# mLSTM phase rebuilt with a lag of one step, and the key part of its decay logarithm added by TensorE in PSUM

### What does this kernel compute?

```python
log_f = jax.nn.log_sigmoid(fg)
cs = concatenate([zeros((1, 1)), cumsum(log_f, axis=0)], axis=0)
log_d = where(tri(s), (cs - cs.T)[1:, 1:] + ig.T, neg)       # s = 64, per sequence and head
m = max(log_d, axis=-1, keepdims=True)
d = exp(log_d - m)
c = q @ (k.T / sqrt(dh)) * d                                   # 4 heads, dh = 32
n = maximum(sum(c, axis=-1, keepdims=True), exp(-m))
h = c / (n + eps) @ v                                          # then a per-head rms norm, x = x + h
```

### What was edited?

The mLSTM phase is written anew, with three sets of context buffers and with all of the work of a group from its sums to its output in one step. The context in row form is loaded by DMA straight into its padded place, and not copied by GpSimd. The block-diagonal queries and their four narrow copies are gone: the scores are 32 matmuls, one for each tile, head and sequence. The running maximum is taken on 32 rows for each sequence and spread by TensorE with a constant selector (`pick`). The key part u, before added by VectorE, is added by a matmul of the identity with u broadcast, in the same PSUM bank, and ScalarE takes the exponential from PSUM. The input norm is applied by ScalarE and no more by VectorE. The PSUM banks are assigned anew, and `run` has fewer mLSTM steps.

```diff
@@ mlstm @@
+        def sums(g):
+            pe.wait_ge(s_logf, g + 1)
+            if g == 0:
+                pe.wait_ge(w["q"], N)
+            wait(pe, s_floor, g)
+            pe.matmul(ps_small[:, C0:C0 + 2 * GH].rearrange("p (n x) -> p n x", n=2), c("tri"),
+                      logf[:, 0:GH].unsqueeze(1).broadcast_to([P, 2, GH]), start=True, stop=True,
+                      skip_group_check=True)
+            for s in range(2):
+                out = ps_small[heads(s), U0:U0 + SEQ]
+                pe.matmul(out, igate[rows(s), :], c("ident")[rows(s), rows(s)], start=False, stop=False,
+                          skip_group_check=True)
+                mm = pe.matmul(out, logf[rows(s), :], c("tri")[rows(s), rows(s)], start=False, stop=True,
+                               skip_group_check=True)
+            mm.then_inc(s_uT, 1)
+
+        def negm(g):
+            pe.wait_ge(s_u, g + 1)
+            pe.wait_ge(s_scan, g + 1)
+            for s in range(2):
+                mm = pe.matmul(ps_small[rows(s), M0:M0 + GH], umaxT[heads(s), :], pick[heads(s), :, s * SEQ],
+                               start=False, stop=True, skip_group_check=True)
+            mm.then_inc(s_neg, 1)
+
+        def decay_logs(g, b):
+            pe.wait_ge(s_scan, g + 1)
+            if g == 0:
+                pe.wait_ge(w["v"], N)
+                pe.wait_ge(w["k"], N)
+                pe.wait_ge(s_pick, 16)
+            pe.wait_ge(s_u, g + 1)
+            wait(pe, s_decay, 2 * g + b - 1)
+            pe.matmul(ps_decay[b], t["ident16"][:], t["keyquery16"][:], start=True, stop=False,
+                      skip_group_check=True)
+            pe.matmul(ps_decay[b].rearrange("p (x t) -> p x t", t=SEQ), c("ident"),
+                      u[:, 8 * b:8 * b + 8].unsqueeze(2).broadcast_to([P, 8, SEQ]), start=False, stop=False,
+                      skip_group_check=True)
+            for n in range(8):
+                mm = pe.matmul(ps_decay[b][:, n * SEQ:(n + 1) * SEQ], pick[:, 8 * b + n, :], umaxT[:],
+                               start=False, stop=True, skip_group_check=True)
+            mm.then_inc(s_mbc, 1)
+
+        def scores(g):
+            if g == 0:
+                pe.wait_ge(w["masked"], N)
+                pe.wait_ge(w["pv"], WIN * N)
+                pe.wait_ge(w["res"], N)
+            wait(pe, s_weight, 2 * g)
+            wait(pe, s_ho, g)
+            for j in range(GT):
                 for hd in range(MH):
                     for s in range(2):
-                        at = (j % 2) * MH * (MHD + 1) + hd * (MHD + 1)
-                        mm = pe.matmul(ps_score[s * SEQ:(s + 1) * SEQ, j // 2, at:at + MHD + 1],
-                                       weight[s * SEQ:(s + 1) * SEQ, j * MH + hd, :],
-                                       ctxpad[s * SEQ:(s + 1) * SEQ, par, j, hd, :], start=True, stop=True)
+                        at = slice(j * P + s * SEQ, j * P + (s + 1) * SEQ)
+                        mm = pe.matmul(ps_score[hd // 2][rows(s), hd % 2, j * SEQ:(j + 1) * SEQ],
+                                       ctxT[heads(hd), g % NB, at], qT[heads(hd), g % 2, at],
+                                       start=True, stop=True, skip_group_check=True)
+            mm.then_inc(s_st, 1)
+
+        def output(g):
+            pe.wait_ge(s_weight, 2 * (g + 1))
+            pe.wait_ge(s_ctx[g % NB], GT * loaded(g))
+            for j in range(GT):
+                for hd in range(MH):
+                    for s in range(2):
+                        at = (hd % 2 * GT + j) * (MHD + 1)
+                        mm = pe.matmul(ps_out[rows(s), hd // 2, at:at + MHD + 1],
+                                       weight[rows(s), hd * GT + j, :], ctxpad[rows(s), g % NB, j, hd, :],
+                                       start=True, stop=True)
             mm.then_inc(s_av, 1)
 
         def step(i):
...
+            if live(i, 1, N):
+                sums(i - 1)
+                decay_logs(i - 1, 0)
+                negm(i - 1)
+                decay_logs(i - 1, 1)
+            if live(i, 0, N):
+                turn(i)
+            if live(i, 1, N):
+                scores(i - 1)
+            if live(i, 0, N):
+                gates(i)
+            if live(i, 1, N):
+                output(i - 1)
...
     def vector(dve):
+        def outputs(g):
+            out = ps_out[:, :, 0:8 * (MHD + 1)].rearrange("p b (x d) -> p b x d", d=MHD + 1)
+            halves = lambda a: a.rearrange("p (b x) -> p b x", b=2)
+            dve.wait_ge(s_av, g + 1)
+            dve.wait_ge(s_feps, g + 1)
+            dve.scalar_tensor_tensor(out=halves(norm[:]), in0=out[:, :, :, MHD], scalar=1e-6, in1=halves(floor_eps[:]),
+                                     op0=ALU.add, op1=ALU.max).then_inc(s_norm, 1)
+            dve.wait_ge(s_norm, g + 1)
+            dve.reciprocal(inv[:], norm[:]).then_inc(s_inv, 1)
+            dve.wait_ge(s_inv, g + 1)
+            wait(dve, s_hsq, g)
+            wait(dve, s_hr, g)
+            dve.tensor_tensor(ho[:].rearrange("p (b x) d -> p b x d", b=2), out[:, :, :, 0:MHD],
+                              halves(inv[:]).unsqueeze(3).broadcast_to([P, 2, 8, MHD]), ALU.mult).then_inc(s_ho, 1)
+
+        def running_max(g):
+            dve.wait_ge(s_uT, g + 1)
+            wait(dve, s_mbc, 2 * g)
+            wait(dve, s_neg, g)
+            dve.tensor_tensor_scan(umaxT[:], c("seqstart")[0:2 * MHD, 0:SEQ], ps_small[0:2 * MHD, U0:U0 + SEQ], 0.0,
+                                   ALU.add, ALU.max).then_inc(s_scan, 1)
+
+        def key_part(g):
+            dve.wait_ge(s_igate, g + 1)
+            dve.wait_ge(s_uT, g + 1)
+            wait(dve, s_mbc, 2 * g)
+            dve.tensor_tensor(u[:], igate[:, 0:GH], ps_small[:, C0:C0 + GH], ALU.add).then_inc(s_u, 1)
+
...
+        def weights(g, b):
+            dve.wait_ge(s_decay, 2 * g + b + 1)
+            dve.wait_ge(s_st, g + 1)
+            wait(dve, s_av, g)
+            dve.scalar_tensor_tensor(out=weight[:, b * 8:(b + 1) * 8, :].rearrange("p (h x) t -> p h (x t)", h=2),
+                                     in0=ps_score[b], scalar=float(MHD) ** -0.5,
+                                     in1=decay[:, b * 8:(b + 1) * 8, :].rearrange("p (h x) t -> p h (x t)", h=2),
+                                     op0=ALU.mult, op1=ALU.mult).then_inc(s_weight, 1)
+
...
         def step(i):
...
             if live(i, 0, N):
+                input_stats(i)
+            if live(i, 1, N):
+                input_gate(i - 1)
+                log_forget(i - 1)
+            if live(i, 2, N):
+                outputs(i - 2)
+            if live(i, 1, N):
+                key_part(i - 1)
+                running_max(i - 1)
+            if live(i, 3, N):
+                output_stats(i - 3)
+            if live(i, 2, N):
+                mean_squares(i - 2)
+                normed(i - 2)
+            if live(i, 1, N):
+                weights(i - 1, 0)
+                weights(i - 1, 1)
...
@@ scalar: the new order of a step @@
+            if live(i, 1, N):
+                forget(i - 1)
+            if live(i, 2, N):
+                lower_bound(i - 2)
             if live(i, 0, N):
                 norm_rstd(act, nm, eps, i)
+                input_norm(i)
+            if live(i, 2, N):
+                squares(i - 2)
+            if live(i, 3, N):
+                norm_rstd(act, ny, eps, i - 3)
+            if live(i, 1, N):
+                decays(i - 1, 0)
+            if live(i, 2, N):
+                head_rms(i - 2)
+            if live(i, 0, N):
+                turned(i)
+            if live(i, 1, N):
+                decays(i - 1, 1)
+            if live(i, 3, N):
+                output_norm(i - 3)
...
@@ gpsimd @@
-            if live(i, 2, N):
-                g = i - 2
-                wait(pool, s_mbc, 2 * g)
-                pool.wait_ge(s_mlo, g + 1)
-                for part, out in ((umax_r[:].bitcast(F32), spread_hi), (umax_lo[:], spread_lo)):
-                    pool.tensor_tensor(out[:], c("negfold").unsqueeze(1).broadcast_to([P, GH, SEQ]),
-                                       part.unsqueeze(2).broadcast_to([P, GH, SEQ]), ALU.mult).then_inc(s_spread, 1)
-            if live(i, 4, N):
-                g = i - 4
-                pool.wait_ge(s_hr, g + 1)
-                pool.tensor_tensor(group_rows(X, g), group_rows(X, g),
-                                   hr[:].rearrange("p (j h) d -> p j (h d)", j=GT), ALU.add).then_inc(s_x, 1)
-            if live(i, 2, N):
-                g = i - 2
-                pool.wait_ge(s_ctx[par], ctx_count(g))
-                wait(pool, s_av, 2 * (g - 1))
-                pool.tensor_scalar(ctxpad[:, par, :, :, 0:MHD],
-                                   ctx_in[:, par, :, :].rearrange("p j (h d) -> p j h d", d=MHD),
-                                   1.0, None, ALU.mult).then_inc(s_pad, 1)
...
@@ -1438,28 +1454,19 @@
 
 def run(window, mlstm, causal, ffn):
 
-    for i in range(8):
+    for i in range(10):
         window(i)
```

(158 more changed lines are left out.)

353 lines of the change are left out of this document (75 added, 278 removed).

### What does the profiler show before the change?

The page is one execution under the profiler, slowest core; times in us unless marked ns, Lnnn a source line. Parts: engine busy times, 40 slices in busy tenths (PEclk is TensorE's granted clock), DMA queues, the critical chain, the costliest instruction groups (busy, mean ns, idle before and its releaser), DMA issues.

```text
span 943.6 us, 22113 instructions
## 1 busy us (share of the span) xinstructions
PE 823.7 (87%) x8288; PEld 617.2 (65%) x8288; DVE 725.7 (77%) x1592; ACT 490.7 (52%) x1156; POOL 569.1 (60%) x430
## 2 busy tenths in 40 slices
PE   4788966878875789999999879999999999995997
PEld 1344434656644567777787767877787878874885
DVE  4588784576756878888888749869888888884795
ACT  3435321445734566666666544456666666662542
POOL 4277653577454657777777624547777777763341
PEclk9899985676767799999999979999999999997999
DMA  9000000010200000000000000000000000000011
GB/s 290 1 1 0 1 12 0 27 42 24 83 1 0 2 2 1 3 1 3 2 2 2 2 2 1 1 1 2 2 2 2 2 3 1 2 3 1 23 35 34
DMA packets 15160, 14.62 MB, mean 15 GB/s; under 512 B 1024, under 2 KB 12416, under 8 KB 15056
## 3 DMA queue, kind: packets, MB, share of 16 engines
q1 hardware_dynamic: 14384, 12.34, 4.2%
q10 hardware_dynamic: 672, 0.88, 0.3%
HBM read 11.12 MB, written 2.10 MB: 14 GB/s over the span
## 4 chain that ended last, share of the span: by engine, by line
PE 66%; DVE 14%; POOL 7%; issue 6%; ACT 6%; DMA 0%; DVEq 0%; POOLq 0%; ACTq 0%
PE ps_R L960 6%; PE ps_R L971 6%; PE ps_Q L943 5%; PE ps_Q L945 4%; PE ps_Q L944 4%; PE ps_Q L991 4%; PE ps_R L1019 4%; PE ps_R L1286 4%; PE ps_T L232 3%; PE ps_T L1004 2%; PE ps_S L1004 2%; PE ps_O L982 2%; POOL a_acc L467 2%; DVE a_prod L365 2%; PE ps_R L562 2%
## 5 line engine op out<-in xcount | busy, mean ns | idle before, releaser
L1194 POOL TENSOR_TENSOR c_rot<-c_rsum,c_inv 128x1024 f32<-128x1024 f32 x64 | 121.8, 1903 | 118.3 <-ACT c_inv L1087 111.7
L1186 POOL TENSOR_TENSOR c_rsum<-c_rcos,c_rsin 128x512 f32<-128x512 f32 x128 | 160.5, 1274 | 36.1 <-DVE c_rsin L1115 35.8
L1114 DVE TENSOR_TENSOR c_rcos<-ps_Q,c_costab 128x512 f32<-128x512 f32 x128 | 87.8, 686 | 15.7 <-ACT c_sq L1039 14.6
L943 PE MATMUL ps_Q<-wqkv_hi,c_x_hi 128*128 128x512 f32 x192 | 84.2, 438 | 5.6 <-DVE c_x_lo L1135 5.3
L1115 DVE TENSOR_TENSOR c_rsin<-ps_Q,c_sintab 128x512 f32<-128x512 f32 x128 | 87.0, 680 | 0.0
L1101 DVE TENSOR_REDUCE c_ssum<-c_prob 128x8 f32<-128x512 f32 x64 | 43.8, 685 | 51.4 <-ACT c_prob L1079 51.4
L945 PE MATMUL ps_Q<-wqkv_hi,c_x_lo 128*128 128x512 f32 x192 | 77.5, 404 | 0.0
L1050 ACT ACTIVATE c_x_hi<-ps_O 128x128 fp32r<-128x128 f32 x64 | 17.7, 277 | 114.6 <-PE ps_O L983 114.6
L1143 DVE TENSOR_REDUCE c_ss<-c_sq 128x16 f32<-128x1024 f32 x64 | 77.3, 1207 | 0.0
L971 PE MATMUL ps_R<-lwo,c_oT 128*128 128x128 f32 x512 | 75.8, 292 | 1.6 <-ACT c_oT L1071 1.6
L944 PE MATMUL ps_Q<-wqkv_lo,c_x_hi 128*128 128x512 f32 x192 | 77.0, 401 | 0.0
(11 more groups left out here) (217 smaller groups left out, 2257.4 us busy)
## 6 DMA issues: line engine op xcount, KB each, us to landing
b_ctxT<-in_ctxT SPq DMA_DIRECT2D x8, 256.0 KB, 3.2
b_ctx<-in_ctx SPq DMA_DIRECT2D x8, 256.0 KB, 2.9
out<-Y SPq DMA_DIRECT2D x8, 256.0 KB, 2.3
wqkv<-in_wqkv SPq DMA_DIRECT2D x2, 768.0 KB, 8.4
w<-in_w SPq DMA_DIRECT2D x2, 341.0 KB, 5.7
X<-in_x SPq DMA_DIRECT2D x2, 256.0 KB, 4.5
X<-in_x SPq DMA_DIRECT2D x1, 512.0 KB, 8.4
lwo<-in_lwo SPq DMA_DIRECT2D x2, 256.0 KB, 6.4
```

The source lines that it names most:

```text
L943: pe.matmul(out, x_hi[:, g % 2, :], w_hi[:, cols], start=True, stop=False)
L1114: dve.tensor_tensor(rcos[:, heads], qk[:, heads], costab[:, heads], ALU.mult).then_inc(s_rcos, 1)
L1186: pool.tensor_tensor(rsum[:, heads], rcos[:, heads], rsin[:, heads], ALU.add).then_inc(s_rsum, 1)
L1194: pool.tensor_tensor(rot[:], rsum[:], inv[:].unsqueeze(2).broadcast_to([P, 2 * LH, LHD]), ALU.mult).then_inc(s_rot, 1)
```

### How long did it take before?

| | before |
|---|---|
| median of 3 runs | 947.89 us |
| profiled execution's own time | 945.39 us |
| its span | 943.6 us |
| TensorE matmul busy | 823.7 us (87%) |
| VectorE / ScalarE / GpSimd busy | 725.7 / 490.7 / 569.1 us |
| mean granted TensorE clock | 0.91 of full speed |

### Did it help?

New time over old: 1.0574, so slower.

The kernel takes 1001.94 us (median of 4 runs, 1001.88 to 1004.04) against 948.13 us before (4 runs): a ratio of 1.0574, 95% interval 1.0555 to 1.0592. It is 54 us slower. The profiled execution took 1004.04 us, its span is 1002.0 us.

What follows compares the result with a forecast made beforehand. TensorE's in-order queue and its round trips to VectorE and GpSimd were the bound; 158 + 13.5 + 7 x 16 = 284 us, then 52 us to 336 in place of 347.7, 12 us gained: 936 us, range 918 to 954.

Steps and rivals of the forecast that it cites:

- What bounds the stage: mLSTM stage: TensorE's in-order queue and its round trips to VectorE and GpSimd bound it; TensorE busy 17.31 of 20 us before.
- The step of 16 us: One new mLSTM step on TensorE: 16 us, no shorter than before; the gain was to come from fewer steps.
- The sum itself: mLSTM step: TensorE works 14 us and waits about 2.3 us at the head, given as 16 us.
- 12 us of gain: Next phase's seventh tile reached at 336 us in place of 347.7, so 12 us gained.
- The decay logarithm at 2.4 us a half: mLSTM step: per half one bf16 pass, two fp32 passes and 16 narrow ones, about 2.4 us; 1.8 us more a step.
- The scores at 3.6 us: mLSTM step: 16 score matmuls of 1.96 us become 64 instructions at 57 ns, 3.6 us, so 1.7 us more.
- The rest of the step: mLSTM step: gates, turn, sums and output on TensorE stay about 6.5 us.
- The start at 158 us: TensorE's eight mLSTM steps begin at about 158 us, one fewer being mixed into the window phase, and end at 284 us.
- The next phase: Phase after the mLSTM stage: meets almost no mLSTM work and reaches its seventh tile some 52 us later, at 336 us.
- The way to the other side: mLSTM stage: clock stays low, narrow matmuls cost twice the price; step 19 us, kernel 960 us; chance of slower 0.21.

### Why was the prediction wrong?

The main cause: TensorE, the only bound of the new mLSTM stage, ran at a granted clock of 0.50 (1.2 GHz) through the whole of it, busy 19.42 us of 20, where before it had 0.67 to 0.75 in the stage. A step took 23.56 us. With extra wide matmuls laid through the step, which do nothing but keep the clock at 1.00, the same step took 19.80 us. The 26 extra passes take 5.6 us of that at 0.215 us each, so 14.2 us are left for its own part at 2.4 GHz, an estimate. The difference, 9.4 us a step over eight steps, is 75 us, more than the 54 us lost. That the low clock is what the loss hangs on is shown: added work that raised it made the kernel faster. That the whole kernel would have come out some 20 us faster than before at the full clock is worked out, since no run had that clock without the passes that buy it.

Point by point:

- What bounds the stage. The prediction said that TensorE's queue would bound the new phase with the other engines aside. That was right: a step has 0.58 us of waiting, and VectorE, ScalarE and GpSimd were busy 6.42, 5.35 and 3.37 us of 20.
- The step of 16 us. This is the step of the reasoning that failed. The prediction added 14 us of TensorE work and 2.3 us of waiting, with durations taken from rows of before that were partly at the full clock and partly at the low one, and took for granted that the mix of clocks would stay. It did not: the work took 22.98 us and the wait 0.58, in all 23.56 us, 7.6 us more than forecast, over eight steps 60 us. At 2.4 GHz the step would have come out below the forecast (14.2 us with its wait, by the estimate above).
- The sum itself. Its terms, 3.6 us for the scores, 4.8 for the two decay halves and 6.5 for the rest, make 14.9 us and not 14; with the wait that is a step of 17.2 us. Eight such steps would have put the forecast some 10 us higher, at about 946 us, so most of the 12 us of gain that was forecast rests on this slip and on rounding 16.3 us down to 16.
- The decay logarithm at 2.4 us a half was the worst term: 5.85 us at the low clock and 3.10 us at the full one. The prediction gave no price of their own to the 16 selector instructions of a half. At 57 ns, its price for the narrow matmuls of the scores, they would take 0.9 us; they took 3.6 us, and 1.9 us at the full clock. That price came from the output matmuls. These load 64 weight columns and sit on two disjoint quarters of the array. The selectors load 128 columns of fp32 and went at 225 ns each at the low clock and 120 ns at the full one.
- The scores at 3.6 us were priced too high. 64 instructions took 1.22 us, 19 ns each. They lie in four groups of 32 rows and go side by side, as the Trainium skill says of such tiles ("TensorE: Matmul & The Clock Gate", Part 3: Packing small matmuls); the trace agrees. This hid part of the miss.
- The rest of the step (gates, turn, sums, output) was put at 6.5 us and took 9.7 without waits. The gates account for half of the difference: their sixteen 8-column instructions took 1.89 us before (211.69 to 213.58), where they came after the scores at the high clock, and 3.50 us after. The output had the low clock before too, 3.63 us in the step at 213.58 us.
- The start at 158 us. The first sums began at 167.26 us, as VectorE had the window phase's last residual (165.18), and four tiles of statistics, ahead of the forget gate in its queue: 9 us off. Eight steps from there ended at 352.3 us in place of 284.
- The next phase. 52 us from the last output to its seventh tile was right: 52.9 us. TensorE's mLSTM work was indeed over after eight steps.
- The way to the other side. The prediction named it, a clock that stays low and narrow matmuls at twice their price, and gave it a step of 19 us and 960 us, with a chance of 0.21 for any slowdown. The mechanism is the one that came; the step rose by 7.6 us over the forecast and not by 3.

Where the 54 us went: with the key part given back to VectorE alone, the kernel took 975.05 us, 27 us less, the clock still at 0.50 and a step at 20.0 us. So the addition by TensorE (1.84 us a half at this clock, against 0.69 us for the VectorE addition that it replaces, on an engine that had room) is half of the loss. The other half is the rebuilt phase at the low clock: its selector matmuls took 3.6 us a half, where the whole decay logarithm had taken 3.0 us a step, and its gates nearly twice as long as before.

The clock was moved from several sides. Twelve wide 512-column matmuls a step, as pure extra work, made the kernel 25 us faster (977.07 us). Thirty-two of them once at the start lifted the clock until 9 us after the last of them, and then it stayed down for the rest of the stage (1008.21 us). The same twelve a step, with the key part added by VectorE so that its 512-column matmul no longer stood behind them, did not lift it and cost their plain 40 us (1015.29 us); twenty a step lifted it again (983.82 us). In the kernel before, the clock rose (close to 176 us) behind six 512-column decay matmuls, as sixteen 256-column score matmuls began. The change took out the scores of 256 columns and cut up the decay group. That this is what lost the clock fits all these runs, but it is not shown: putting those very matmuls back was not tried. The Trainium skill ("TensorE: Matmul & The Clock Gate", Part 1: The HAM clock gate) says that the default is the slow state and that sustained matmul activity releases it. By that rule a TensorE almost without gaps would have run at 2.4 GHz, and the step would have taken about 14.2 us, what the run that held the clock leaves for it; the trace does not agree: with TensorE busy 19.42 of 20 us the clock stayed at 1.2 GHz, and the measurement decides.

### What carries over to other kernels?

A busy TensorE is not a fast one, as this stage shows (19.42 us of 20 at half of the clock): read the granted clock of the stage beside its busy share, find out which matmuls stand ahead of each rise, and before removing those, price the whole stage at 1.2 GHz. When work is moved to TensorE from engines that have room, it must be priced by a row of the same shape (weight columns, moving columns, position in the array), at the clock that the new stage will have. And an edit that gains alone can lose with another one where both touch the clock: test them together.

### What was not expected of the hardware?

- TensorE was busy 19.42 of 20 us and still had 0.50 of its clock, from 132 to 352 us.
- Added work made the kernel faster: 12 matmuls more in each step, 1001.94 to 977.07 us.
- 64 score instructions on 32 rows and 64 columns each took 1.28 us, 16 selector matmuls with 128 weight columns 3.67 us, at the same clock.
- Two edits worth 27 us and 25 us alone cost 13 us together.
- In the kernel before, the granted clock stayed at 1.00 in a window in which TensorE was busy 1.44 us of 4 (208 to 212 us).
